# Emitting the second half of each attention chunk after the first half of the next one

## The edit

The chunk body is cut in two functions. `emit_front(c)` is everything up to the gated output, which now goes to a new two-slot tile `og` instead of `qs`. `emit_back(c)` is the rest, with statistics columns of its own (`scol2`). The loop emits front(0), front(1), back(0), front(2), back(1), and so on. The barrier is gone, and tokens name each tile's last reader in its place. The load of x for chunk c+2 is emitted in back(c), after the addition that reads the slot; before, the load for chunk c+1 stood at the start of chunk c. The first two x loads stand before the loop. The rotary embedding writes its first product into its bf16 output and combines it there, so that one scratch tile each for q and k is dropped. The stage switches used for debugging are removed.

```diff
@@ rotary embedding
-                t1 = s.emit(eng, lambda e: e.tensor_tensor(
-                    s1[:, :, :], x1v, cos_v, ALU.mult), after=after_toks)
-                t2 = s.emit(eng, lambda e: e.tensor_tensor(
-                    s2[:, :, :], x2v, sin_v, ALU.mult))
-                t3 = s.emit(eng, lambda e: e.tensor_tensor(
-                    dv[:, :, 0:32], s1[:, :, :], s2[:, :, :], ALU.subtract))
+                s.emit(eng, lambda e: e.tensor_tensor(
+                    s2[:, :, :], x2v, sin_v, ALU.mult), after=after_toks)
+                s.emit(eng, lambda e: e.tensor_tensor(
+                    d1, x1v, cos_v, ALU.mult))
+                s.emit(eng, lambda e: e.tensor_tensor(
+                    d1, d1, s2[:, :, :], ALU.subtract))
...
@@ front: starts with the statistics of x
+                ln_toks, rs_ap, nmrs_ap = emit_ln_stats(
+                    scol, xc, [tok_x[c]] +
+                    ([prev["scol_rd"]] if prev["scol_rd"] else []))
...
@@ front: ends with the gated output
-                t_og = s.emit(V, lambda e: e.tensor_tensor(
-                    qs[:, :], pbig1[:, :], gateb[:, :], ALU.mult),
-                    after=[t_intra_last, t_inter_last, t_gate])
+                t_og = s.emit(V, lambda e, sl=sl: e.tensor_tensor(
+                    og[:, sl, :], pbig1[:, :], gateb[:, :], ALU.mult),
+                    after=[t_intra_last, t_inter_last, t_gate] +
+                          ([prev["og_rd2"][sl]] if prev["og_rd2"][sl] else []))
...
+                return f
+
+            def emit_back(c, f):
+                xc = f["xc"]
+                sl = c % 2
+                ogs = og[:, sl, :]
+                ln_toks, rs_ap, nmrs_ap = emit_ln_stats(
+                    scol2, ogs, [f["t_og"]] +
+                    ([prev["scol2_rd"]] if prev["scol2_rd"] else []))
...
@@ back: after the addition of x
-                prev["x_free"] = [t_x1]
+                if c + 2 < n_chunks:
+                    tok_x[c + 2] = s.emit(SY, lambda e, c=c: e.dma_start(
+                        xb[:, c % 2, :], x[(c + 2) * C:(c + 3) * C, :]),
+                        after=[t_x1], dma="dx0" if (c + 2) % 2 == 0 else "dx1")
...
@@ the loop
-                s.barrier()
+            fstate = {}
+            for i in range(n_chunks + 1):
+                if i < n_chunks:
+                    fstate[i] = emit_front(i)
+                if i >= 1:
+                    emit_back(i - 1, fstate.pop(i - 1))
```

More of the change, by code:

```diff
@@ L206, in build @@
             dump = ae(nc.sbuf_tensor("dump", [128, E], BF16))
+            og = ae(nc.sbuf_tensor("og", [128, 2, E], F32))
             scol = ae(nc.sbuf_tensor("scol", [128, 32], F32))
+            scol2 = ae(nc.sbuf_tensor("scol2", [128, 32], F32))
             pbig0 = ae(nc.psum_tensor("pbig0", [128, 1024], F32))
@@ L264, in build @@
                     ALU.mult), after=[t_bwo_ev, t_gam, t_wo]))
-            tok_x = [None] * NCH
+            tok_x = [None] * (NCH + 2)
             tok_x[0] = s.emit(SY, lambda e: e.dma_start(xb[:, 0, :], x[0:C, :]), dma="dx0")
+            if n_chunks > 1:
+                tok_x[1] = s.emit(SY, lambda e: e.dma_start(
+                    xb[:, 1, :], x[C:2 * C, :]), dma="dx1")
             t_cos = s.emit(SY, lambda e: e.dma_start(cosb[:, :], cosr[0:C, :]), dma="dtab")
@@ L304, in emit_ln_stats @@
+                    colbuf[:, c_m:c_m + 1], ALU.mult), after=[t_m])
                 t_b = s.emit(V, lambda e: e.tensor_tensor(
-                    scol[:, c_b:c_b + 1], scol[:, c_a:c_a + 1],
-                    scol[:, c_msq:c_msq + 1], ALU.subtract), after=[t_a, t_msq])
+                    colbuf[:, c_b:c_b + 1], colbuf[:, c_a:c_a + 1],
+                    colbuf[:, c_msq:c_msq + 1], ALU.subtract), after=[t_a, t_msq])
                 t_s = s.emit(S, lambda e: e.activation(
-                    scol[:, c_s:c_s + 1], scol[:, c_b:c_b + 1], AF.Sqrt),
+                    colbuf[:, c_s:c_s + 1], colbuf[:, c_b:c_b + 1], AF.Sqrt),
@@ L315, in emit_ln_stats @@
+                    colbuf[:, c_rs:c_rs + 1], ALU.mult), after=[t_rs])
                 t_nmrs = s.emit(V, lambda e: e.tensor_scalar(
-                    scol[:, c_nmrs:c_nmrs + 1], scol[:, c_mrs:c_mrs + 1], -1.0,
+                    colbuf[:, c_nmrs:c_nmrs + 1], colbuf[:, c_mrs:c_mrs + 1], -1.0,
                     None, ALU.mult), after=[t_mrs])
-                return ([t_rs, t_nmrs], scol[:, c_rs:c_rs + 1],
-                        scol[:, c_nmrs:c_nmrs + 1])
+                return ([t_rs, t_nmrs], colbuf[:, c_rs:c_rs + 1],
+                        colbuf[:, c_nmrs:c_nmrs + 1])
@@ L338, in emit_rope @@
-                t5 = s.emit(eng, lambda e: e.tensor_tensor(
+                d1, d2 = dv[:, :, 0:32], dv[:, :, 32:64]
+                s.emit(eng, lambda e: e.tensor_tensor(
[4 more added lines that the diff above has]
+                    d1, d1, s2[:, :, :], ALU.subtract))
+                s.emit(eng, lambda e: e.tensor_tensor(
@@ L339, in emit_rope @@
                     s2[:, :, :], x2v, cos_v, ALU.mult))
+                s.emit(eng, lambda e: e.tensor_tensor(
+                    d2, x1v, sin_v, ALU.mult))
                 t6 = s.emit(eng, lambda e: e.tensor_tensor(
-                    dv[:, :, 32:64], s1[:, :, :], s2[:, :, :], ALU.add))
+                    d2, d2, s2[:, :, :], ALU.add))
                 return t6
-            for c in range(n_chunks):
+            prev.update({
+                "scol_rd": None, "scol2_rd": None, "ln1b_rd": None,
+                "ln1T_rd": None, "qs_rd": None, "ks_rd": None,
+                "qro_rd": None, "kro_rd": [], "vb_rd": [],
+                "qT_rd": [], "kT_rd": [], "th_rd": None,
+                "sb_o_rd": None, "outT_rd": None, "og_rd2": [None, None],
+                "t_mask": [None, None],
+            })
@@ L345, in build, with emit_front @@
+            def emit_front(c):
+                f = {}
                 sl = c % 2
[L346 to L349, removed]
                 if c > 0:
-                    t_cos = s.emit(SY, lambda e, c=c: e.dma_start(
+                    s.emit(SY, lambda e, c=c: e.dma_start(
@@ L352, in build @@
                         cosb[:, :], cosr[c * C:(c + 1) * C, :]),
-                        after=[prev["rope_done_v"], prev["rope_done_g"]], dma="dtab")
-                    t_sin = s.emit(SY, lambda e, c=c: e.dma_start(
+                        after=[prev["rope_done_v"], prev["rope_done_g"]],
+                        dma="dtab")
+                    s.emit(SY, lambda e, c=c: e.dma_start(
                         sinb[:, :], sinr[c * C:(c + 1) * C, :]),
-                        after=[prev["rope_done_v"], prev["rope_done_g"]], dma="dtab")
@@ L368, in build @@
+                        dma="dtab")
+                    f["tab"] = ("dtab", s.cnt["dtab"])
+                else:
+                    f["tab"] = t_cos
+                xc = xb[:, sl, :]
+                f["xc"] = xc
+                f["c"] = c
+                ln_toks, rs_ap, nmrs_ap = emit_ln_stats(
+                    scol, xc, [tok_x[c]] +
+                    ([prev["scol_rd"]] if prev["scol_rd"] else []))
                 t_ln1 = s.emit(S, lambda e, rs_ap=rs_ap, nmrs_ap=nmrs_ap, xc=xc:
@@ L370, in build @@
                                             bias=nmrs_ap, scale=rs_ap),
[L371 to L377, removed]
+                               after=ln_toks +
+                               ([prev["ln1b_rd"]] if prev["ln1b_rd"] else []))
+                prev["scol_rd"] = t_ln1
                 t_tr = None
@@ L383, in build @@
                         after=[t_ln1, prev["ptr_free"], t_idb] if j == 0 else [])
+                prev["ln1b_rd"] = t_tr
                 t_ln1T = s.emit(S, lambda e: e.copy(
-                    ln1T[:, :, :], ptr[:, :, :]), after=[t_tr])
+                    ln1T[:, :, :], ptr[:, :, :]),
+                    after=[t_tr] +
+                    ([prev["ln1T_rd"]] if prev["ln1T_rd"] else []))
                 prev["ptr_free"] = t_ln1T
-                if stage <= 1:
-                    s.barrier()
-                    continue
                 t_qmm = None
@@ L413, in build @@
                 t_sq_ = s.emit(S, lambda e: e.activation(qs[:, :], pbig0[:, :],
-                                                         AF.Silu), after=[t_qmm])
+                                                         AF.Silu),
+                               after=[t_qmm] +
+                               ([prev["qs_rd"]] if prev["qs_rd"] else []))
                 t_sk_ = s.emit(S, lambda e: e.activation(ks[:, :], pbig1[:, :],
[L416 to L422, removed]
+                                                         AF.Silu),
+                               after=[t_kmm] +
+                               ([prev["ks_rd"]] if prev["ks_rd"] else []))
                 t_vmm = None
@@ L438, in f @@
                                         start=(k == 0), stop=(k == KT - 1))
```

(128 more changed lines are left out.)

56 lines of the change are left out of this document (20 added, 36 removed).

## The program it belongs to

```python
# sandwich block, B=8, N=4096, E=1024, 16 heads of 64
x = x + layernorm(attn(layernorm(x)))
x = x + layernorm(moe_ffn(layernorm(x)))

def attn(x):                       # linear attention, causal, no softmax
    q = rope(silu(x @ Wq)); k = rope(silu(x @ Wk)); v = x @ Wv
    energy = einsum('bnhd,bmhd->bhnm', q, k) * tril
    out = einsum('bhnm,bmhd->bnhd', energy, v)
    out = out * sigmoid(x @ Wg1 @ Wg2)
    out = layernorm(out) * gamma + beta
    return out @ Wo
...
# moe_ffn: router, top 2 of 8 experts, each 1024 -> 2048 -> 1024; all experts computed
```

## Baseline

| what | us |
|---|---|
| timed runs | 7306.02 and 8075.92 |
| the profiled execution's own time | 7300.25 |
| its span, slowest core | 7298.7 |
| spans of all cores | 7283.7 to 7298.7 |
| TensorE busy over the span | 4939.1 (68%) |
| stretch 190 to 2900 us (attention chunks): TensorE busy | 1170.5 of 2710 |
| same stretch: VectorE busy | 802.8 |
| same stretch: ScalarE busy | 658.1 |
| same stretch: GpSimd busy | 253.6 |
| same stretch: granted TensorE clock | 0.61 |
| stretch 3100 to 7299 us (mostly experts): TensorE busy | 3586.5 of 4199 |

### Its profile

The page is one execution under the profiler, slowest core; times in us unless marked ns, Lnnn a source line. Parts: engine busy times, 40 slices in busy tenths (PEclk is TensorE's granted clock), DMA queues, the critical chain, the costliest instruction groups (busy, mean ns, idle before and its releaser), DMA issues.

```text
span 7298.7 us, 63458 instructions; the slowest of 8 cores (7283.7 to 7298.7 us)
## 1 busy us (share of the span) xinstructions
PE 4939.1 (68%) x23024; PEld 2259.5 (31%) x23024; DVE 1391.6 (19%) x2892; ACT 1571.1 (22%) x2185; POOL 305.5 (4%) x236
## 2 busy tenths in 40 slices
PE   2444444444444444569999999993299999999970
PEld 1222222222222222224444444441044444444430
DVE  1332232332232232210000000002200000000013
ACT  1222222222222222221122112211211221112111
POOL 0100000000110000000000000000000000000000
PEclk8666666666666666779999999997599999999985
DMA  3000000000000001032112222021101222112202
GB/s 67 21 21 21 21 21 21 21 25 26 21 21 21 21 21 24 1 51 47 27 21 47 47 47 34 14 47 51 65 12 35 47 47 47 22 26 47 47 22 89
DMA packets 92130, 241.53 MB, mean 33 GB/s; under 512 B 7528, under 2 KB 7784, under 8 KB 91824
## 3 DMA queue, kind: packets, MB, share of 16 engines
q0 software_dynamic: 54096, 136.65, 11.3%
q1 hardware_dynamic: 37728, 100.83, 3.9%
HBM read 332.15 MB, written 41.94 MB: 51 GB/s over the span
## 4 chain that ended last, share of the span: by engine, by line
PE 46%; DMA 6%; DVE 2%; ACT 2%; issue 1%; SPq 0%; DVEq 0%; ACTq 0%; POOLq 0%
PE peo L947 24%; PE peh L910 21%; DMA ew_bf<-ew 3%; DMA tc<-ts 2%; DMA out<-x1c 1%; ACT ylnb L995 1%; ACT ehb L921 1%; DVE yf L984 1%; DVE sc L832 1%; DVE x1c L998 1%; PE peo L874 0%; ACT yac L890 0%; SPq L978 0%; DVEq L96 0%; ACT sc L846 0%
## 5 line engine op out<-in xcount | busy, mean ns | idle before, releaser
L947 PE MATMUL peo<-ew_bf,ehb 128*128 128x512 bf16 x8192 | 1778.3, 379 | 70.1 <-ACT ehb L921 58.6
L910 PE MATMUL peh<-tT,ew_bf 128*128 128x512 bf16 x8192 | 1783.0, 380 | 0.5 <-ACT ehb L921 0.5
L921 ACT ACTIVATE ehb<-peh,eb_sb 128x512 bf16<-128x512 f32 x1024 | 703.8, 687 | 2855.8 <-PE peh L910 2855.6
L947 PEld LDWEIGHTS peo<-ew_bf,ehb 128*128 128x128 bf16 x8192 | 796.8, 98 | 1051.6 <-issue 99.9
L910 PEld LDWEIGHTS peh<-tT,ew_bf 128*128 128x128 bf16 x8192 | 802.5, 98 | 971.6 <-issue 8.4
L960 DVE SCALAR_TENSOR_TENSOR yac<-peo,wsb,yac 128x1024 bf16<-128x1024 f32 x256 | 328.7, 1284 | 3373.1 <-PE peo L947 3361.1
L509 PE MATMUL pbig<-vb,eT 128*128 128x64 bf16 x512 | 108.8, 213 | 280.5 <-DVE eT L504 280.5
L629 PE MATMUL ptr<-identbf,sb_o 128*128 128x128 bf16 x256 | 32.4, 306 | 389.4 <-ACT sb_o L617 389.4
L504 DVE TENSOR_TENSOR eT<-pm,trium 128x128 bf16<-128x128 f32 x512 | 149.4, 292 | 640.0 <-PE pm L497 640.0
L558 PE MATMUL ptr<-identbf,sb_o 128*128 128x128 bf16 x256 | 32.4, 307 | 289.7 <-ACT sb_o L549 289.7
L874 PE MATMUL peo<-eb_bf,wTsb 8*128 8x512 bf16 x64 | 31.8, 595 | 271.6 <-ACT yac L890 263.6
(11 more groups left out here) (138 smaller groups left out, 3205.3 us busy)
## 6 DMA issues: line engine op xcount, KB each, us to landing
ew_bf<-ew POOLq DMA_DIRECT2D x30, 4096.0 KB, 27.5
xb<-x SPq DMA_DIRECT2D x32, 512.0 KB, 4.7
x1s<-x1b SPq DMA_DIRECT2D x32, 512.0 KB, 2.6
x1c<-x1s SPq DMA_DIRECT2D x32, 512.0 KB, 3.3
out<-x1c SPq DMA_DIRECT2D x32, 512.0 KB, 2.6
cosb<-cosr SPq DMA_DIRECT2D x32, 256.0 KB, 4.6
sinb<-sinr SPq DMA_DIRECT2D x32, 256.0 KB, 5.1
ts<-sb_o SPq DMA_DIRECT2D x32, 256.0 KB, 2.0
```

The source lines that it names most:

```text
L910: return e.matmul(ph[:, :], ew1_bf[:, k, m * 128:(m + 1) * 128], tT[:, k, tstart:tstart + 512], start=(k == 0), stop=(k == KT - 1))
L921: e.activation(ehb[:, m, :], ph[:, :], AF.Silu, bias=eb1_sb[:, eidx, m:m + 1]),
L947: return e.matmul(po[:, nh * 512:(nh + 1) * 512], ehb[:, k, sub * 128:(sub + 1) * 128], ew2_bf[:, k, nh * 512:(nh + 1) * 512], start=(k == ...
```

## Forecast, written ahead of the run

No engine was taken as the limit in attention: each chunk is one long dependent chain across engines. Gains of 0.57 us times 32 chunks, 18 us, off 7304 us gave 7285 us, range 7258 to 7315 us.

## On the chip

The kernel needs nearly the same time, 0.29% less.

The changed kernel is faster by 0.3%: the ratio of its time to the kernel before is 0.9971, with a 95% interval of 0.996 to 0.9982. On 7300 us that is 21 us (13 to 29). The lowest times are 7270.6 us after and 7297.41 us before. The averages are 7280 us after and 7302 us before, and 7280 us lies in the forecast range. In some executions of every kernel one die or both ran at a lower granted clock and took longer; the ratios, the averages and the readings of profiles in this document leave those out. The profiled execution took 7277.06 us.

A forecast was written before the change was run, and what follows sets the result against it.

The forecast's parts named there:

- a front and a back emitted whole do not overlap: Attention loop: engines go in emission order, nothing of a back is woven into a front, so only two places can gain.
- 0.5 us at the seam: Seam between chunks: ScalarE's square of x stays behind the copy into tT, so the variance step moves up about 0.5 us.
- 0.07 us at the gated output: Gated output: ScalarE's square runs during the head loop, VectorE's 1.22 us sum still follows the gated product; perhaps 0.07 us goes.
- the late load of x: Seam: the load, issued behind the x1 store, lands 4.7 us later, still before ScalarE's square of x.
- a load of 10 us behind the store: Load of x: every chunk waits some 3 us, less 0.6 gained; time near 7380 us; slower by over 2% chance 0.04.
- nothing from the rotary embedding: Rotary embedding in the front: no gain expected, because it keeps its six operations.
- The sum: Whole kernel: 0.57 us times 32 chunks is 18 us, from 7304 us to 7285 us.

## Afterwards

### Why the prediction was right on the order and wrong on the embedding

**The main cause of the outcome.** The kernel became 0.3% faster, and not more, because the new order lets neighbouring chunks overlap almost nowhere. The larger part of the gain is the removed barrier. VectorE's sum of the next x no longer waits for the copy into tT, and the seam, the stretch from the last normalization of a chunk to the first of the next, falls from 7.33 to 6.79 us. With the barrier put back alone it was 7.30 us, and the attention phase ended 20 us later (2842.5 us against 2822.4). The smaller part is the rotary embedding: put alone into the kernel before, it moved that end from 2853.8 to 2841.5 us, 12 us. The two make 32 us and the changed kernel shows 31.

**Right: a front and a back emitted whole do not overlap.** The forecast argued that each engine still goes in emission order, so only two places could gain. With the fronts and backs put back into the old order the chunk period was 85.70 us against 85.72 with the new one. The changed kernel with its barrier back and the kernel before with the new embedding differ only in the new order, the two-slot gated output, the moved loads and the tokens. Their attention phases end at 2842.5 and 2841.5 us, so these are together worth nothing.

**Right: 0.5 us at the seam, because the square is behind the copy.** The forecast gave 0.5 us there, since ScalarE's square of x would still stand behind its copy into tT; the trace shows 0.54 on average. With the square put ahead of the copy the same stretch fell by another 1.80 us, which shows that it was this square that ended last.

**A small miss: 0.07 us at the gated output.** The forecast let ScalarE's square of the older chunk run early there and gave 0.07 us for it. It is 0.01 us in the chunk read from the trace, and nothing on average. The square ended off the chain, since VectorE's sum and the step behind it take 1.65 us with or without it.

**Right: the late load of x.** The fear was a load of 10 us behind the store. It lands in 4.3 us; VectorE waits 1.22 us for it, in the shadow of the square. In the old order, without the barrier, x was loaded a chunk ahead and VectorE did not wait for it, and yet the variance step came no earlier (1.41 us behind the copy into tT against 1.40). Once the square was put ahead of the copy the wait came into the open: VectorE's sum stood 1.37 us for x, and the variance step followed the sum.

**The step that failed: nothing from the rotary embedding.** The forecast put this term at nothing because there are six operations before and six after. The embedding alone took 0.45 us off each chunk, 12 us off the attention phase. Counting operations missed that the combining steps now read and write the bf16 tile in place, with their other input still f32, which takes GpSimd 1163 ns instead of 1262, and 1417 instead of 1526 while VectorE is busy too. VectorE's products take 1.56 us beside GpSimd and 0.69 us once it is done, and each that starts beside a GpSimd step ends 0.55 us after that step. So a shorter GpSimd shortens VectorE, which is on the chain: with the embedding alone the piece from the copy of v to the copy of k's transposes fell from 12.45 to 12.25 us. In the changed kernel, 0.06 us of that is left, because GpSimd starts later: SiLU of k starts 0.05 us later behind SiLU of q, and GpSimd 0.12 us later behind SiLU of k (0.26 us after its end instead of 0.14). With the barrier back both were as before and the piece was 12.23 us; what holds them up without it is not shown. The GPSIMD Engine Reference of the Trainium skill says in its section Key points that GpSimd shares its SBUF interfaces with VectorE and contends with VectorE instructions that have two SBUF inputs. These rows agree: a two-input product takes 1.56 us in the one case and 0.69 in the other.

**Left out: TensorE's clock.** The sum treated matmul groups as fixed. They are not. Each chunk's q and Wo groups (the matmuls by Wq and by Wo) start at a granted clock of 0.50 (1.2 GHz) after a stretch with little matmul work, in all 116 of each that were read, and reach 2.4 GHz only within the group. In the changed kernel the mean q matmul took 504 ns instead of 517 and the mean Wo matmul 501 instead of 513. The q piece, from the copy into ln1T to SiLU of q, was 0.18 us shorter than before, and the Wo piece, from one normalization to the next around Wo, 0.24 us. Of the 0.18 us, 0.15 came with the barrier's removal and was cancelled by the later start of GpSimd. Of the 0.24 us, 0.21 came along with the embedding alone. Why the clock rose sooner just then is shown for neither. So of the 0.45 us per chunk that the embedding alone brought, 0.20 lies in its own steps and 0.24 in these two pieces. That the clock sets the group's length is shown: with the square ahead of the copy the q piece grew from 7.82 to 8.93 us and took back most of 1.80 us, and with filler matmuls ahead of it the clock was at 1.00 from the first q matmul and the piece took 6.19 us. TensorE: Matmul & The Clock Gate of the Trainium skill describes, in its section "HAM oscillation — how this bites in real kernels", loops whose waits drop TensorE to its slow clock again for every tile, so that each tile pays for the rise. This trace agrees, with 0.50 in the first 3 us of a q group.

**The sum.** The forecast added up 18 us and put the time at 7285 us (7304 less 18 is 7286); 21 us were measured (13 to 29). The size is right partly by luck: 17 us for the seam (31 times 0.54) was understood, and about 14 us of embedding and clock was missed. In turn the phases behind attention, which the change doesn't touch, took 4443.7 us against 4437.4 as a mean of eight cores, and gave some 6 us back. Single cores scatter there by up to 19 us within one profile, and the cause of the 6 us stays open.

### What to carry to other kernels

Splitting a loop body in two and emitting the halves of neighbouring iterations in turn is no overlap by itself: on engines that work in emission order, the later half's instructions have to stand between those of the other half, at the places where the engine idles. (No run here weaves them so.) Look at each engine's own queue for the instruction that ends last, and move that one: here one square, which took 1.80 us off the stretch between two chunks and brought the next wait, for the load of x, into the open. Where TensorE starts its groups at the slow clock after every wait, a shorter wait can be paid back by slower matmuls, so read the granted clock of the group together with the wait that you shorten.

### What was not expected of the hardware

With ScalarE's square of x put ahead of the copy into tT, 1.80 us less per chunk on the path to the q matmuls moved the period by 0.40 us only: the granted clock rose later in the q group (0.56 in its second 3 us instead of 0.98), and the stretch from the copy into ln1T to SiLU of q took 1.11 us more. Adding 18 matmuls of 128x256 per chunk, which nothing reads, took 3.10 us off the period of that kernel (85.32 to 82.22) and made it 1.7% faster than the kernel before (0.9829). GpSimd is faster by 0.1 us on a 128x512 sum or difference when one of its two inputs is bf16 and is also its output, while VectorE's same step after GpSimd's end stays at 692 ns. And a two-input step of VectorE that started beside a step of GpSimd ended 0.55 us after that step, so that 0.1 us less on GpSimd was 0.1 us less on VectorE.
